# A cap of two tiles in flight on the load stream of a graph-layer kernel

### What does this kernel compute?

```python
h = relu(layernorm(x))                          # 5120 x 64
u = par_u[0] * par_u[1] * (diag_u[:, None] * h[:nu] @ W_u) + h[:nu]
i = par_i[0] * par_i[1] * (diag_i[:, None] * h[nu:] @ W_i) + h[nu:]
e = concatenate([u, i])
g = adj @ (adj.T @ e)                           # adj: 5120 x 5120, float32
x = x + layernorm(g) * ln_gamma + ln_beta + h
# two more layers prune edges of adj by scores; where no edge is left they add 0
x = x + layers(relu(layernorm(x)), adj)
```

### Which lines change?

Before a tile's transfers are issued, SyncE also waits until the tile two places ahead of it has landed, that is, until all of that tile's transfers have signalled from all 16 engines. The ring, the tiles and the order of transfers stay as they are.

```diff
 SLOTS = 5
+IN_FLIGHT = 2
 PARTS = 5
 ...
             if u >= SLOTS:
 
                 sp.wait_ge(tile_used, u - SLOTS + 1)
+            if u >= IN_FLIGHT:
+
+                sp.wait_ge(loaded[(u - IN_FLIGHT) % SLOTS], LOADED_AT[u - IN_FLIGHT])
             for slab, b, at, size in pieces(first, n):
                 sp.dma_start(tile(u)[:, at:at + size, :], o.slab_v[slab][panel][:, b:b + size, :])\
                   .then_inc(loaded[u % SLOTS], 16)
```

### What did one profiled run look like?

How to read it: one execution, slowest core, us unless ns; L and a number is a source line. 1 busy time by engine, 2 the same in 40 slices (tenths; PEclk the granted TensorE clock), 3 DMA queues, 4 the chain that set the end, 5 groups by cost and what they waited for, 6 DMA issues and landing times.

```text
span 338.4 us, 3035 instructions; the slowest of 8 cores (335.7 to 338.4 us)
## 1 busy us (share of the span) xinstructions
PE 268.0 (79%) x1323; PEld 114.6 (34%) x1323; DVE 68.0 (20%) x102; ACT 39.9 (12%) x75; POOL 1.7 (1%) x11
## 2 busy tenths in 40 slices
PE   0789899987968956979999685647899987899760
PEld 0645533425315312434343121114443322333230
DVE  4388720101002910010800000000042000030022
ACT  1416301001001000513000000003310000210010
POOL 2000000000000000000000000000000000000000
PEclk9959999996896999899999979997979998999996
DMA  7999999999999999999899999999999999999500
GB/s 196 328 336 348 352 337 343 351 339 340 348 349 342 332 346 341 333 347 342 283 315 324 340 347 346 339 359 342 342 342 334 332 340 343 341 342 336 197 0 27
DMA packets 12547, 106.75 MB, mean 315 GB/s; under 512 B 1392, under 2 KB 1648, under 8 KB 5104
## 3 DMA queue, kind: packets, MB, share of 16 engines
q1 hardware_dynamic: 12528, 106.49, 92.7%
HBM read 106.32 MB, written 0.16 MB: 315 GB/s over the span
## 4 chain that ended last, share of the span: by engine, by line
DMA 47%; PE 44%; ACT 4%; DVE 2%; issue 1%; SPq 1%; DVEq 0%; ACTq 0%
DMA own_ring<-slab 47%; PE ps L1894 28%; PE ps L1886 7%; PE ps L1934 5%; PE ps L1875 2%; ACT own_turned L1716 2%; DVE own_edge L1811 1%; ACT own_h_t L1705 1%; PE ps L1924 1%; PE ps L1922 1%; ACT own_wide L1726 0%; PE ps L1868 0%; PE ps L1977 0%; SPq L1664 0%; DVE own_rest L1856 0%
## 5 line engine op out<-in xcount | busy, mean ns | idle before, releaser
L1894 PE MATMUL ps<-own_ring,own_emb 128*64 128x512 f32 x800 | 190.9, 623 | 31.4 <-DMA own_ring<-slab 29.8
L1894 PEld LDWEIGHTS ps<-own_ring,own_emb 128*64 128x64 f32 x800 | 56.5, 143 | 148.2 <-issue 95.3
L1886 PE MATMUL ps<-own_ident,own_ring 128*128 128x128 f32 x200 | 33.1, 317 | 15.4 <-DMA own_ring<-slab 12.2
L1886 PEld LDWEIGHTS ps<-own_ident,own_ring 128*128 128x128 f32 x200 | 25.2, 160 | 28.5 <-issue 16.3
L1811 DVE COPY own_edge<-ps 128x512 f32<-128x512 f32 (+1 forms) x6 | 3.6, 602 | 147.9 <-PE ps L1922 145.5
L1716 ACT ACTIVATE own_turned<-ps 128x512 f32<-128x512 f32 x50 | 28.1, 597 | 40.4 <-PE ps L1886 40.3
L1798 DVE TENSOR_REDUCE own_greatest<-own_turned 128x1 f32<-128x10240 f32 (+3 forms) x4 | 27.3, 6817 | 18.7 <-ACT own_turned L1716 18.7
L1934 PE MATMUL ps<-own_turned,own_edge 128*64 128x320 f32 x160 | 25.6, 444 | 2.7 <-DVE own_edge L1811 2.7
L1726 ACT ACTIVATE own_wide<-ps 128x512 f32<-128x512 f32 x6 | 3.4, 595 | 169.3 <-PE ps L1894 169.3
L1934 PEld LDWEIGHTS ps<-own_turned,own_edge 128*64 128x64 f32 x160 | 11.2, 138 | 17.4 <-issue 8.8
L1776 DVE TENSOR_TENSOR own_h<-ps,own_small 128x512 f32<-128x512 f32 x5 | 3.5, 691 | 66.2 <-PE ps L1875 66.2
(11 more groups left out here) (43 smaller groups left out, 32.9 us busy)
## 6 DMA issues: line engine op xcount, KB each, us to landing
own_ring<-slab SPq DMA_DIRECT2D x19, 2048.0 KB, 20.8
own_ring<-slab SPq DMA_DIRECT2D x20, 1536.0 KB, 18.0
own_ring<-slab SPq DMA_DIRECT2D x17, 1024.0 KB, 19.4
own_ring<-slab SPq DMA_DIRECT2D x10, 768.0 KB, 16.2
own_ring<-slab SPq DMA_DIRECT2D x8, 512.0 KB, 17.6
own_ring<-slab SPq DMA_DIRECT2D x2, 1280.0 KB, 17.5
own_x<-x_turned SPq DMA_DIRECT2D x5, 256.0 KB, 11.4
own_ring<-slab SPq DMA_DIRECT2D x4, 256.0 KB, 18.1
```

Of the source, the lines that this page charges most:

```text
L1886: done = nc.tensor.transpose(k.bank(TURN_BANKS[n % 2], P, m * P), tile(u)[:, at, c:c + P], o.ident[:])
L1894: return nc.tensor.matmul(k.bank(PANEL_BANKS[panel][q // 2], rows=slice(D * half, D * half + D)), o.emb[:, b, :], tile(u)[:, at, q * BANK: ...
```

### How long did it take before?

| What | Value |
| --- | --- |
| Median of three runs | 340.95 us |
| The profiled execution's own time | 340.26 us |
| Span of its slowest core (core 4) | 338.4 us |
| Spans of the eight cores | 335.7 to 338.4 us |
| Mean granted TensorE clock, core 4 | 0.935 |
| TensorE matmul busy | 268.0 us (79%) |
| Adjacency queue, share of 16 DMA engines | 92.7% |
| HBM read | 106.32 MB, 315 GB/s over the span |
| Chain that ended last | DMA 47%, TensorE 44% |
| SyncE at the tile issue, waiting for TensorE | 269.6 us, 54 times |

### Did it help?

Change in run time: +1.6%.

The kernel with the cap takes 345.78 us (median; 344.59 to 350.26), the kernel before took 340.53 us in the same rounds: a ratio of 1.016, with a 95% interval of 1.0123 to 1.0196, in which the one run of the chip's slower state (350.26 us) is left out. The profiled execution took 348.27 us, 2.5 us more than the median; its slowest core (core 2) spans 346.5 us.

The account below looks back on a forecast made before the run. The prediction took the stream of tiles to bound the kernel; removing TensorE's wait for one late tile gave 340.95 - 1.7 = 339.3 us, range 335.5 to 345.0, with nothing counted for earlier landings before 160 us.

Parts of the forecast that it names:

- What bounds the kernel: Whole kernel: the stream of tiles bounds it, with DMA engines busy from 53 to 138 us at 342 GB/s.
- The next tile is already queued when the wait ends, so a core's queue should not run dry: At each capped issue: a small transfer needs 1.8 us from issue to landing, against 4.6 us for a 1536 KB tile.
- With the lead capped, and the rate kept, this tile comes about 2 us earlier: Near the stream's end: the tile landing at 315.05 us comes earlier, and 1.72 us of idle TensorE vanish.
- TensorE's last 7.09 us of work: End of the stream: TensorE then works 7.09 us, which hides a later issue of the last small tiles.
- The way to the other side: Tiles of 1536 KB: leads exceed 2.8 us, leading engines run dry; 344 to 347 us; slower by over 0.3%: chance 0.28.

### Why was the prediction wrong?

The forecast was 339.3 us, faster by the 1.7 us that TensorE had waited for one late tile near the end; measured were 345.78 us, 1.6% slower than before.

**What bounds the kernel: right.** The adjacency stream sets the end, and the change acts through it: in the profiled executions the last tile lands 5.9 us later on the median core (319.3 to 325.2 us), and the work after it takes 17.4 us as before.

**"The next tile is already queued when the wait ends, so a core's queue should not run dry": this step failed, and it is the main cause.** The prediction put the price of the shorter queue at nothing. What the runs show in its place is a price that depends on how much stays queued behind the tile that lands. With 2 MB queued the rate held (342 GB/s before, 341 with the cap, from 53 to 125 us, means of the cores), with 1.5 MB it fell (337 to 328, from 138 to 216 us), and with 1 MB it fell most (337 to 307, in a run with the first panel cut to 1 MB tiles). With the cap kept only for the 2 MB tiles the kernel took 342.2 us against 341.86 before, which is no difference that can be measured; with the cap only for the smaller ones 346.99 us. With three tiles in flight instead of two the loss was gone: 341.06 us.

The step rested on a comparison: a small store needs 1.8 us from issue to landing, and a 1.5 MB tile takes 4.6 us to move. The 4.6 us are too long, because the wait ends with the slowest of 16 engines and the others are already ahead. By the signals under the cap, the first engine lands the next tile 3.9 us later with 2 MB tiles, 3.2 us with 1.5 MB and 2.2 us with 1 MB (medians), not 6.1, 4.6 and 3.1 us. But 3.2 us would still cover 1.8 us. With 1.5 MB the rate is nevertheless lowest, 312 GB/s, 2.0 us after the landing. So the 1.8 us of a store on an empty queue do not tell either when a shorter queue begins to cost.

**"With the lead capped, and the rate kept, this tile comes about 2 us earlier": the lead was cut, the gain didn't come.** The lead is that of some DMA engines over others. The spread between a tile's first and last signal fell in the first panel from 3.18 to 2.29 us, and there the rate was kept. Yet that panel landed at 134.5 us instead of 133.8. Leading engines lost their lead, and the slowest got nothing for it. At the end the rate wasn't kept either, and the tile that had been waited for until 315.05 us landed at 318.56 us.

**TensorE's last 7.09 us of work were to hide a later issue of the last small tiles: wrong.** The last tile, 0.5 MB, went out only at 321.10 us, when the tile two places ahead, of 1 MB, had landed, and landed at 325.68 us; before, all tiles had been issued by 307.7 us. From the landing of the last 2 MB tile to the end of the stream it took 5.8 us before and 7.1 us with the cap (slowest cores; medians 6.1 and 7.2 us), and TensorE waited 0.90 us for the last one.

**The way to the other side had the right direction and size, and its condition was not what happened.** It said that the lead of some engines would exceed 2.8 us (4.6 less 1.8), that these would run dry, and that the kernel would take 344 to 347 us. But under the cap the spread in the second panel was 1.62 us in the median, and over 2.8 us for 1% of the tiles (before the change 2.45 us and 30%); and in the rate's hole there 15.9 of 16 packets were still under way. Engines short of packets are seen only with 1 MB tiles (14.2). That this path's times hold the measured one is therefore partly luck.

**What stays open.** How much of the need for a longer queue is the slowest engine's lag and how much is the time from an issue to its data was not separated; a release on a part of the 16 signals wasn't tried. Nor is it shown why packets take longer in the hole of 1.5 MB tiles while as many of them are under way.

### What carries over to other kernels?

A cap on loads in flight is better counted in bytes than in tiles. Here 2 MB behind the tile that lands were enough, as one tile of 2 MB or as two of 1 MB, while 1.5 MB lost 3% of the rate and 1 MB 9%. So a cap sized on the largest tile fails where the tiles get smaller, above all at the end of the stream, where it also issues the last tiles late. That the queue has to cover the lag of the slowest DMA engine and the time until the new transfer's data flow is a reading that fits these numbers, not one that they prove. Narrowing the engines' spread brought no gain by itself, and the DMA share can read 1.00 while the rate falls: compare GB/s, stretch by stretch.

### What did the runs show of the hardware?

The 16 engines of a core finish a tile 2 to 3 us apart even in an undisturbed stream (medians of 2.45 to 3.21 us by panel). Meanwhile the rate of a core holds at 340 to 343 GB/s with all cores streaming (53 to 125 us). The Trainium skill's "HBM Reference", section "Specifications (TRN2)", gives about 358 GB/s for a core whose neighbour streams too; these stretches stay below that.

In the profiled execution of the capped kernel three of eight cores had a longer tail as well: 20.1 to 20.8 us after the last landing, against 17.2 to 17.5 us on the other five and 17.2 to 17.7 us on all cores before. The slices of TensorE's granted clock (core 2, tenths) end at the lower of its two levels, 1.2 GHz. It fell at 328.1 us, after short runs of TensorE with waits of 1.56, 0.94 and 0.90 us for the last tiles between them; core 0, with waits of 1.05, 1.30 and 1.34 us, fell only at 333.6 us, when its large products were done:

```profile
PEclk9969999995896999999999989896999998999955
```

The chain shows the price, first of this kernel, then of the kernel before: the same 16 products take 4.56 and 2.40 us.

```profile
329.49 4.56 PE ps L1938 x16
```

```profile
324.56 2.40 PE ps L1934 x16
```

The kernel with the cap only on the smaller tiles was as slow with tails of 17.2 to 17.6 us on all cores, so this isn't the main cause; why only three cores fell so early is not known.
